# Eleven float32 activations kept per half, one block of down ranks, and fewer identity products in the tail of a four-stage adapter kernel

## The chip, the cores and the metric

The program runs on one core of one Trainium2 chip. A core has a matrix engine (TensorE, PE), a vector engine (VectorE, DVE), an activation engine (ScalarE, ACT), a general engine (GpSimd, POOL), a queue processor that issues most transfers (SyncE, SP) and 16 DMA engines. The metric is the device time of one execution in microseconds (us), as a median of runs. Before the change it was 293.77 us (three runs: 292.32, 293.77, 293.79).

## What is computed

Four residual stages over x of shape (8, 128, 512), so 1024 tokens of width 512, all in float32:

```
x = x + base(x) + 2 * mixture of low-rank experts (8 experts, top 2, rank 16)      # stage 0
x = x + x @ w_eff.T        # w_eff: weight quantized to a codebook, plus a low-rank delta
gate = x @ W_gate.T + 0.5 * B_gate[i] @ (A_gate[i] @ x)       # stage 2, F = 1376, rank 16
up   = x @ W_up.T   + 0.5 * B_up[i]   @ (A_up[i]   @ x)       # i: adapter of the batch element
act  = silu(gate) * up
x = x + act @ W_down.T + 0.5 * B_down[i] @ (A_down[i] @ act)
x = x + A3[k] @ (B3[k] @ x)                                   # stage 3, rank 16, k: adapter
```

The change touches stage 2 (`A_down[i] @ act`, the "down ranks") and stage 3 together with the writing of the result.

## The kernel before

**Layout.** Everything is kept transposed: the width (512 = 4 chunks of 128, index c or o) lies on the partitions, the tokens along the free dimension. The 1024 tokens are two halves of 512 columns; a half is four batch elements of 128 tokens, or two pairs p of 256 columns. PSUM has eight banks of 128 x 512 float32: GATE, UP, TDOWN, SPARE = 0 to 3 and DOWN = 4 to 7, one for each chunk of the output.

**Products in two parts.** A wide product is made of three products in a rounded format (float32r): each operand is split into a high part (a cast by ScalarE, line 688) and a low part (whole less high, by VectorE, line 933), and `three()` multiplies high by high, high by low and low by high (lines 365 to 367). The low-rank projections at lines 471 (gate and up ranks) and 537 (down ranks) are single products in full float32, which the trace records as two entries each.

**Stage 2.** The hidden width 1376 is padded to eleven tiles j of 128. For each half, TensorE goes in an order that is written out by hand: gate(j), up(j), then down(j-1). A gate or an up is 12 wide products and two products with the stacked adapter ranks (line 510); a down is 12 wide products into the four DOWN banks. ScalarE takes silu of the GATE bank (line 848), VectorE multiplies by the UP bank and writes `act` (line 1159, `act_up`), ScalarE casts it (`act_hi`) and VectorE makes `act_lo` (`act_split`). The weights of each tile come in by SP's queue two tiles ahead and are split in the same way.

**Down ranks.** `t_down(h, tiles)` (line 529) multiplies the float32 `act` of each tile, for each batch element, by a 128 x 16 slice of `adr` (line 537) into the TDOWN bank. `act` has `ACTS = 6` slots, so it is run twice in a half: behind up(6) for tiles 0 to 5 (24 products, 48 entries) and behind down(9) for tiles 6 to 10 (20 products, 40 entries). From tile 6 on, `act_up` overwrites a slot and so waits for the casts of the tile that lay there and for the block (`s_td`). The ranks in TDOWN are then split (`z_split`, lines 828 and 1176), spread by two products with a selecting matrix (`t_select`, lines 482 and 483), cast to `td`, and multiplied by B_down (`down_lora`, line 562).

**Tail.** After `down_lora(1)` the second half of stage 3 runs (`last_results`). ScalarE and VectorE split the DOWN banks into `dn_hi` and `dn_lo`. TensorE multiplies y and dn, in high and low parts, by the adapters B3 into the SPARE bank (line 571, 32 products). VectorE masks and scales that (`tm`, line 1187), ScalarE casts it (`t_hi`), VectorE makes `td` out of both (line 1189). Meanwhile TensorE adds y and dn into the result banks by products with the identity (lines 591 and 592): for chunks o = 0 and 2 y and dn (four products each), for o = 1 and 3 dn alone (two each), as VectorE adds y there. Then come the products with A3 and `td` (line 618), two per chunk, chunk by chunk. ScalarE copies o = 0 and 2 to `y`, VectorE adds o = 1 and 3 to `y` (line 1268), and four stores of 256 KB go out.

Of the kernel before, what the change touches and what calls it, by code (L numbers as in the profile page):

```python
# [43 lines left out]


WHOLE = 256
ACTS = 6

GATE, UP, TDOWN, SPARE, DOWN = 0, 1, 2, 3, 4

# [1 line left out]
def program(nc, t):  # L52
    with ExitStack() as ctx:
# [13 lines left out]
        def sem(name):  # L67
# [27 lines left out]
        gated = sb("gated", [P, NB, E, R])  # L95
        gh_hi = sb("gh_hi", [P, TOK], F32R)
        gh_lo = sb("gh_lo", [P, TOK], F32R)
        assert cursor[0] - early_act >= ACTS * H * 4
        early = cursor[0]
        lora1 = sb("lora1", [R1, 2, D])  # L100
        b0_hi = sb("b0_hi", [P, D], F32R)
# [37 lines left out]

        act_hi = sb("act_hi", [P, 2, H], F32R, at=region2 + 16 * KB)  # L140
        act_lo = sb("act_lo", [P, 2, H], F32R, at=region2 + 20 * KB)
        act = sb("act", [P, ACTS, H], at=early_act)
        silu_g = sb("silu_g", [P, 2, H], at=region2 + 28 * KB)

        tg = sb("tg", [P, 2, H], F32R, at=region2)
# [55 lines left out]
                             "v_gh", "v_q", "v_w", "v_w1t"))  # L201
        v_step, a_step, a_n, a_low, v_own, v_idle, a_ident, a_dn, v_dn, a_out = (
            sem(n) for n in ("v_step", "a_step", "a_n", "a_low", "v_own", "v_idle", "a_ident", "a_dn", "v_dn", "a_out"))
        a_z, v_z, a_td, v_zero, v_yf, v_tu, a_tg, a_sel, s_sel, v_tm, v_tl, v_act, v_al, v_wg, v_wd, v_bl, v_out = (
            sem(n) for n in ("a_z", "v_z", "a_td", "v_zero", "v_yf", "v_tu", "a_tg", "a_sel", "s_sel", "v_tm", "v_tl", "v_act", "v_al", "v_wg", "v_wd", "v_bl", "v_out"))

        p_chain, p_one, p_bd, p_a3, p_b3 = (
            sem(n) for n in ("p_chain", "p_one", "p_bd", "p_a3", "p_b3"))
# [7 lines left out]
        def half(h):  # L216
            return slice(h * H, (h + 1) * H)
# [145 lines left out]
        def _(pe):  # L363
# [162 lines left out]
                    pe.wait_ge(v_act, 2 * q + s)  # L526
                gate_or_up(1, UP, s, h, s_u)

            def t_down(h, tiles):
                pe.wait_ge(ld_ad, 16 * NB)  # L530
                pe.wait_ge(v_act, NJ * h + tiles[-1] + 1)
                if h == 1 and tiles[0] == 0:
                    pe.wait_ge(v_z, 3)
                for j in tiles:
                    for b in range(HB):
                        row, cols = b * 2 * R, slice(b * BT, (b + 1) * BT)
                        last = nc.tensor.matmul(ps[row:row + R, TDOWN, cols], adr[:, HB * h + b, j],  # L537
                                                act[:, j % ACTS, cols], start=(j == 0), stop=(j == NJ - 1),
                                                skip_group_check=True, tile_position=(0, row))
                last.then_inc(s_td, 1)  # L540

# [43 lines left out]
            def last_results():  # L585


                banks = (GATE, UP, TDOWN, DOWN)

                def add(o, hi, lo, start):  # L590
                    nc.tensor.matmul(ps[:, banks[o]], ident_r[:], hi, start=start, stop=False, skip_group_check=True)  # L591
                    nc.tensor.matmul(ps[:, banks[o]], ident_r[:], lo, start=False, stop=False, skip_group_check=True)  # L592

                pe.wait_ge(p_b3, 2)
                pe.wait_ge(v_out, KC)
                for c in range(KC):
                    b3_product(1, c, y_hi[:, c, half(1)], y_lo[:, c, half(1)], c == 0, False)
                for c in range(KC):
                    pe.wait_ge(a_dn, c + 1)
                    pe.wait_ge(v_dn, c + 1)  # L600
                    last = b3_product(1, c, dn_hi[:, c], dn_lo[:, c], False, c == KC - 1)
                last.then_inc(s_t3, 1)
                pe.wait_ge(a_ident, 1)
                for o in range(KC):
                    if o % 2 == 0:
                        add(o, y_hi[:, o, half(1)], y_lo[:, o, half(1)], True)
                    add(o, dn_hi[:, o], dn_lo[:, o], o % 2 == 1)
                for o in range(KC):
                    out_three(1, o, banks[o])

            def out_three(h, o, bank):
                if h == 0 and o > 0:
# [9 lines left out]
            for h in range(2):  # L622
# [40 lines left out]
                for j in range(3, NJ):  # L663
                    gate(*at(j), h)
                    up(*at(j), h)
                    if j == ACTS:
                        t_down(h, range(ACTS))
                    down(*at(j - 1))
                    if h == 1 and j == ACTS:
                        out_three(0, 3, SPARE)  # L670
                t_down(h, range(ACTS, NJ))
                if h == 0:
                    down(*at(NJ - 1))
                else:
# [11 lines left out]
        def _(act_e):  # L686
# [129 lines left out]
            def z_split(k):  # L816
                bank = (UP, SPARE, TDOWN, TDOWN)[k]
                rank_rows = 2 * R if k < 2 else R
                act_e.wait_ge(v_zero, 2)
                if k < 2:  # L820
                    act_e.wait_ge(s_ta, k + 1)
                else:
                    act_e.wait_ge(s_td, 2 * (k - 1))
                if k > 0:
                    act_e.wait_ge(s_sel, (0, 2, 4, 5)[k])
                for b in range(HB):
                    rows, cols = slice(b * 2 * R, b * 2 * R + rank_rows), slice(b * BT, (b + 1) * BT)
                    nc.scalar.activation(z_hi[rows, cols], ps[rows, bank, cols], ACT.Copy, scale=0.5).then_inc(a_z, 1)
# [21 lines left out]
            def act_split(q, s):  # L850
                n = 2 * q + s
                act_e.wait_ge(v_act, n + 1)
                if not (isinstance(q, int) and q == 0):
                    act_e.wait_ge(s_d, n - 1)
                cast(act_hi[:, s], act[:, n % NJ % ACTS]).then_inc(a_ah, 1)

            def ranks_hi(k):
                act_e.wait_ge(v_tm, k)
# [49 lines left out]
            for c in range(KC):  # L908
                act_e.wait_ge(s_dn, KC + c + 1)
                cast(dn_hi[:, c], ps[:, DOWN + c]).then_inc(a_dn, 1)  # L910
            ranks_hi(2)
            for o, bank in ((0, GATE), (2, TDOWN)):
                act_e.wait_ge(s_o3, KC + o + 1)
                cast(y[:, o, half(1)], ps[:, bank]).then_inc(a_out, 1)
# [6 lines left out]
        def _(dve):  # L921
# [224 lines left out]
            def act_up(q, s):  # L1146
                n = 2 * q + s
                dve.wait_ge(s_u, n + 1)
                dve.wait_ge(a_silu, n + 1)
                h, j = n // NJ, n % NJ  # L1150
                if j >= ACTS:
                    dve.wait_ge(a_ah, n - ACTS + 1)
                    dve.wait_ge(v_al, n - ACTS + 1)
                    dve.wait_ge(s_td, 2 * h + 1)
                elif h == 1:
                    dve.wait_ge(a_ah, NJ)
                    dve.wait_ge(v_al, NJ)
                    dve.wait_ge(s_td, 2)
                TT(act[:, j % ACTS], silu_g[:, s], ps[:, UP], ALU.mult).then_inc(v_act, 1)  # L1159

            def act_split(q, s):
                dve.wait_ge(a_ah, 2 * q + s + 1)
                dve.wait_ge(v_act, 2 * q + s + 1)
                lo_of(act_lo[:, s], act[:, (2 * q + s) % NJ % ACTS], act_hi[:, s]).then_inc(v_al, 1)

            def whole_result(h, c):
                dve.wait_ge(s_l1[h], c + 1)
# [42 lines left out]
            for h in range(2):  # L1210
# [41 lines left out]
                for j in range(3, NJ):  # L1252
# [2 lines left out]
                    act_split(*at(j))  # L1255
                    if h == 0 or j < NJ - 2:
                        split_wgu(*at(j + 2))
                    if h == 1 and j == ACTS:
                        out_result(0, 3, SPARE)
                z_split(2 + h)  # L1260
            for c in range(KC):
                dve.wait_ge(a_dn, c + 1)
                lo_of(dn_lo[:, c], ps[:, DOWN + c], dn_hi[:, c]).then_inc(v_dn, 1)
            ranks_stacked(2, s_t3, 2, SPARE, 2.0)
            dve.wait_ge(v_yf, 2 * KC)
            for o, bank in ((1, UP), (3, DOWN)):
                dve.wait_ge(s_o3, KC + o + 1)
                TT(y[:, o, half(1)], y[:, o, half(1)], ps[:, bank], ALU.add).then_inc(v_out, 1)
# [128 lines left out]
```

## Time and profile before

| What | Before |
|---|---|
| median of three runs | 293.77 us |
| profiled execution, its own time | 292.29 us |
| its span, first to last instruction | 290.5 us |
| TensorE busy | 284.2 us, 98% |
| VectorE busy | 174.5 us, 60% |
| ScalarE busy | 132.7 us, 46% |
| GpSimd busy | 50.8 us, 17% |
| granted TensorE clock, mean | 1.000 |
| moved by DMA | 34.69 MB, mean 119 GB/s |

The profile is of one execution, whose own time stands in the second line; durations and starts in this document are from it. The time outside the span is 1.79 us. A busy time is the union of an engine's instructions; the products of TensorE are pipelined and their entries overlap, so what one of them costs is read from start to start, not from its length.

### The profile page before, as it was taken

To read this page: it belongs to the slowest core of one execution; us is meant where nothing else is said; L and a number is where in the kernel's file an instruction comes from. 1 tells how busy PE (TensorE), PEld (TensorE's weight loads), DVE (VectorE), ACT (ScalarE), POOL (GpSimd) and SP (SyncE) were. 2 spreads that over 40 slices of the span, in tenths; PEclk is the share of its full clock that TensorE was granted. 3 is DMA by queue.
4 is the path that set the end of the run, shared out by engine and by line. 5 is a ranking of instruction groups with operands and counts; after the bars stand their busy time and mean duration, and the time that the engine had idled before them with its cause. 6 is when DMAs were issued, how large, how long until landed. Compare 5 with 4: busy or idle time off the path is not lost.

```text
span 290.5 us, 4913 instructions
## 1 busy us (share of the span) xinstructions
PE 284.2 (98%) x1555; PEld 232.8 (80%) x1555; DVE 174.5 (60%) x294; ACT 132.7 (46%) x235; POOL 50.8 (17%) x64
## 2 busy tenths in 40 slices
PE   8999999999999999999999999999999999999994
PEld 3698888887888888888888878888788888888783
DVE  5999999968986553335433464957276453342342
ACT  2789878437755444234442354542153433232232
POOL 0201000049997000000000000000699000000000
PEclk9999999999999999999999999999999999999999
DMA  6965232224415434432343332122755424500003
GB/s 157 399 228 177 87 104 63 84 68 132 138 39 184 125 131 144 128 106 83 120 147 128 116 126 66 59 88 76 210 171 192 153 71 144 181 2 1 0 2 144
DMA packets 22220, 34.69 MB, mean 119 GB/s; under 512 B 3700, under 2 KB 12020, under 8 KB 22196
## 3 DMA queue, kind: packets, MB, share of 16 engines
q1 hardware_dynamic: 21092, 34.04, 36.4%
q10 hardware_dynamic: 1104, 0.35, 0.5%
q8 instruction: 13, 0.21, 0.3%
q14 instruction: 11, 0.09, 0.1%
HBM read 32.29 MB, written 2.10 MB: 118 GB/s over the span
## 4 chain that ended last, share of the span: by engine, by line
PE 94%; DMA 3%; SPq 1%; issue 0%; DVE 0%; DVEq 0%
PE ps L365 27%; PE ps L366 26%; PE ps L367 26%; PE ps L510 4%; DMA y<-x_dram 3%; PE ps L393 3%; PE ps L571 2%; PE ps L537 2%; PE ps L562 1%; PE ps L471 1%; PE ps L446 1%; PE ps L618 0%; PE ps L592 0%; PE ps L591 0%; PE ps L483 0%; PE ps L482 0%
## 5 line engine op out<-in xcount | busy, mean ns | idle before, releaser
L365 PE MATMUL ps<-y_hi,wgu_hi 128*128 128x512 f32 x176 | 69.0, 392 | 0.2
L366 PE MATMUL ps<-y_lo,wgu_hi 128*128 128x512 f32 x176 | 68.8, 391 | 0.0
L367 PE MATMUL ps<-y_hi,wgu_lo 128*128 128x512 f32 x176 | 68.5, 389 | 0.0
L1159 DVE TENSOR_TENSOR act<-silu_g,ps 128x512 f32<-128x512 f32 x22 | 15.1, 686 | 59.3 <-PE ps L510 48.4
L688 ACT ACTIVATE act_hi<-act 128x512 fp32r<-128x512 f32 x22 | 13.9, 633 | 63.6 <-DVE act L1159 63.6
L367 PEld LDWEIGHTS ps<-y_hi,wgu_lo 128*128 128x128 f32 x176 | 33.1, 188 | 7.1
L365 PEld LDWEIGHTS ps<-y_hi,wgu_hi 128*128 128x128 f32 x176 | 33.0, 188 | 7.0 <-issue 0.9
L366 PEld LDWEIGHTS ps<-y_lo,wgu_hi 128*128 128x128 f32 x176 | 33.1, 188 | 5.9
L365 PE MATMUL ps<-act_hi,wd_hi 128*128 128x512 f32 x88 | 34.9, 397 | 0.0
L366 PE MATMUL ps<-act_lo,wd_hi 128*128 128x512 f32 x88 | 34.5, 392 | 0.0
L367 PE MATMUL ps<-act_hi,wd_lo 128*128 128x512 f32 x88 | 34.3, 390 | 0.0
L933 DVE TENSOR_TENSOR wgu_lo<-wgu,wgu_hi 128x1024 fp32r<-128x1024 f32 x22 | 29.2, 1326 | 6.0 <-ACT wgu_hi L688 6.0
L848 ACT ACTIVATE silu_g<-ps 128x512 f32<-128x512 f32 x22 | 13.1, 596 | 39.2 <-PE ps L510 39.1
L1312 POOL CAST bd<-bdr 128x512 fp32r<-128x512 f32 x4 | 3.1, 785 | 152.5 <-DMA bdr<-bd_dram 152.4
L933 DVE TENSOR_TENSOR act_lo<-act,act_hi 128x512 fp32r<-128x512 f32 x22 | 15.3, 695 | 14.1 <-ACT act_hi L688 14.0
L688 ACT ACTIVATE wgu_hi<-wgu 128x1024 fp32r<-128x1024 f32 x22 | 23.0, 1046 | 0.0
L933 DVE TENSOR_TENSOR wd_lo<-wd,wd_hi 128x512 fp32r<-128x512 f32 x22 | 15.4, 700 | 11.1 <-ACT wd_hi L688 11.1
L365 PEld LDWEIGHTS ps<-act_hi,wd_hi 128*128 128x128 f32 x88 | 16.5, 188 | 3.7 <-issue 0.8
L367 PEld LDWEIGHTS ps<-act_hi,wd_lo 128*128 128x128 f32 x88 | 16.5, 188 | 3.6
L366 PEld LDWEIGHTS ps<-act_lo,wd_hi 128*128 128x128 f32 x88 | 16.6, 189 | 2.7
L688 ACT ACTIVATE wd_hi<-wd 128x512 fp32r<-128x512 f32 x22 | 13.9, 630 | 9.8 <-DMA wd<-wd_dram 8.4
L1138 DVE SCALAR_TENSOR_TENSOR bl<-bl,consts,blr 128x512 fp32r<-128x512 f32 x22 | 18.0, 820 | 0.0
(158 smaller groups left out, 462.0 us busy)
## 6 DMA issues: line engine op xcount, KB each, us to landing
wgu<-wgu_dram SPq DMA_DIRECT2D x22, 512.0 KB, 3.3
blr<-bgu_dram SPq DMA_DIRECT2D x88, 64.0 KB
wd<-wd_dram SPq DMA_DIRECT2D x22, 256.0 KB, 3.7
y<-x_dram SPq DMA_DIRECT2D x4, 512.0 KB, 8.1
out_dram<-y SPq DMA_DIRECT2D x7, 256.0 KB, 3.3
w<-w_dram SPq DMA_DIRECT2D x2, 512.0 KB, 8.2
w_room<-w_dram SPq DMA_DIRECT2D x2, 512.0 KB, 10.1
bdr<-bd_dram SPq DMA_DIRECT2D x8, 128.0 KB
```

What stands on the lines that cost most here:

```text
L365: nc.tensor.matmul(out, w_hi, r_hi, start=start, stop=False, skip_group_check=True)
L366: nc.tensor.matmul(out, w_hi, r_lo, start=False, stop=False, skip_group_check=True)
L367: return nc.tensor.matmul(out, w_lo, r_hi, start=False, stop=stop, skip_group_check=True)
L393: last = nc.tensor.matmul(out, y[:, c, b * BT:(b + 1) * BT], aw[:, c], start=(c == 0), stop=(c == KC - 1))
L510: last = nc.tensor.matmul(ps[:, bank, p * 2 * BT:(p + 1) * 2 * BT], bl[:, s, p, which], tt[:, h, p * 2 * BT:(p + 1) * 2 * BT], start=False ...
L537: last = nc.tensor.matmul(ps[row:row + R, TDOWN, cols], adr[:, HB * h + b, j], act[:, j % ACTS, cols], start=(j == 0), stop=(j == NJ - 1), ...
L571: last = nc.tensor.matmul(ps[:, SPARE, p * 2 * BT:(p + 1) * 2 * BT], w, v[:, p * 2 * BT:(p + 1) * 2 * BT], start=(start and part == 0 and ...
L688: return nc.scalar.activation(out, in_, ACT.Copy)
L848: nc.scalar.activation(silu_g[:, s], ps[:, GATE], ACT.Silu).then_inc(a_silu, 1)
L933: return TT(out, whole, hi.bitcast(F32), ALU.subtract)
L1138: nc.vector.scalar_tensor_tensor(whole, whole.bitcast(F32), minus_b_lo, blr[:, s].rearrange("p a u f -> p (a u f)"), ALU.mult, ALU.add).th ...
L1159: TT(act[:, j % ACTS], silu_g[:, s], ps[:, UP], ALU.mult).then_inc(v_act, 1)
```

## The change

- `act` has eleven slots of 128 x 512 float32, one for each tile: six where they were, three behind the splits of the gate and up weights, two between `act_lo` and `silu_g`.
- `t_down(h)` is run once in a half, behind down(9), for all eleven tiles: 44 products. It waits for all eleven activations of its half.
- `act_up` waits, in half 1 only, for the two splits of the same tile of half 0 and for half 0's block.
- Tail: the identity products of dn for o = 1 and 3 are gone (eight are left of twelve). VectorE adds the DOWN banks 1 and 3 to `y` in two new instructions (`with_down`), the first ahead of `tm`, the second behind `td`.
- `tm`, `t_hi` and `td` of the last stage are made in two halves of 256 columns, each with its own signal. The products of line 618 run over the first 256 columns of all four chunks and then over the second, and wait for each half.

```diff
-        act = sb("act", [P, ACTS, H], at=early_act)
+        act_a = sb("act_a", [P, 6, H], at=early_act)
+        act_b = sb("act_b", [P, 3, H], at=region + 28 * KB)
+        act_c = sb("act_c", [P, 2, H], at=region2 + 24 * KB)
+        act = [act_a[:, k] for k in range(6)] + [act_b[:, k] for k in range(3)] + [act_c[:, k] for k in range(2)]
...
-            def t_down(h, tiles):
+            def t_down(h):
                 pe.wait_ge(ld_ad, 16 * NB)
-                pe.wait_ge(v_act, NJ * h + tiles[-1] + 1)
-                if h == 1 and tiles[0] == 0:
+                pe.wait_ge(v_act, NJ * (h + 1))
+                if h == 1:
                     pe.wait_ge(v_z, 3)
-                for j in tiles:
+                for j in range(NJ):
...
-                                                act[:, j % ACTS, cols], start=(j == 0), stop=(j == NJ - 1),
+                                                act[j][:, cols], start=(j == 0), stop=(j == NJ - 1),
...
                 pe.wait_ge(a_ident, 1)
-                for o in range(KC):
-                    if o % 2 == 0:
-                        add(o, y_hi[:, o, half(1)], y_lo[:, o, half(1)], True)
-                    add(o, dn_hi[:, o], dn_lo[:, o], o % 2 == 1)
-                for o in range(KC):
-                    out_three(1, o, banks[o])
+                for o in (0, 2):
+                    add(o, y_hi[:, o, half(1)], y_lo[:, o, half(1)], True)
+                    add(o, dn_hi[:, o], dn_lo[:, o], False)
+                pe.wait_ge(p_a3, 4)
+                for p in range(2):
+                    pe.wait_ge(v_tl, 2 + p)
+                    cols = slice(p * 2 * BT, (p + 1) * 2 * BT)
+                    for o in range(KC):
+                        last = nc.tensor.matmul(ps[:, banks[o], cols], a3[:, 2 + p, o * P:(o + 1) * P], td[:, cols],
+                                                start=(o % 2 == 1 and p == 0), stop=True, skip_group_check=True)
+                        if p == 1:
+                            last.then_inc(s_o3, 1)
...
-                    if j == ACTS:
-                        t_down(h, range(ACTS))
                     down(*at(j - 1))
...
-                t_down(h, range(ACTS, NJ))
+                t_down(h)
...
-            ranks_hi(2)
+            for p in range(2):
+                cols = slice(p * 2 * BT, (p + 1) * 2 * BT)
+                act_e.wait_ge(v_tm, 2 + p)
+                cast(t_hi[:, cols], tm[:, cols]).then_inc(a_th, 1)
...
-                if j >= ACTS:
-                    dve.wait_ge(a_ah, n - ACTS + 1)
-                    dve.wait_ge(v_al, n - ACTS + 1)
-                    dve.wait_ge(s_td, 2 * h + 1)
-                elif h == 1:
-                    dve.wait_ge(a_ah, NJ)
-                    dve.wait_ge(v_al, NJ)
-                    dve.wait_ge(s_td, 2)
-                TT(act[:, j % ACTS], silu_g[:, s], ps[:, UP], ALU.mult).then_inc(v_act, 1)
+                if h == 1:
+                    dve.wait_ge(a_ah, j + 1)
+                    dve.wait_ge(v_al, j + 1)
+                    dve.wait_ge(s_td, 1)
+                TT(act[j], silu_g[:, s], ps[:, UP], ALU.mult).then_inc(v_act, 1)
...
-            ranks_stacked(2, s_t3, 2, SPARE, 2.0)
             dve.wait_ge(v_yf, 2 * KC)
+
+            def with_down(o):
+                TT(y[:, o, half(1)], y[:, o, half(1)], ps[:, DOWN + o], ALU.add).then_inc(v_sum, 1)
+
+            with_down(1)
+            dve.wait_ge(s_t3, 2)
+            for p in range(2):
+                cols = slice(p * 2 * BT, (p + 1) * 2 * BT)
+                nc.vector.scalar_tensor_tensor(tm[:, cols], ps[:, SPARE, cols], 2.0, pair_mask[:, cols],
+                                               ALU.mult, ALU.mult).then_inc(v_tm, 1)
+            for p in range(2):
+                cols = slice(p * 2 * BT, (p + 1) * 2 * BT)
+                dve.wait_ge(a_th, 2 + p)
+                nc.vector.scalar_tensor_tensor(td[:, cols], t_hi[:, cols].bitcast(F32), minus_t_lo, tm[:, cols],
+                                               ALU.mult, ALU.add).then_inc(v_tl, 1)
+            with_down(3)
+            dve.wait_ge(v_sum, 2)
```

## Rows read from the trace of the kernel before

**Rows 1.** Page, chain that ended last: shares of the span by engine.

```profile
PE 94%; DMA 3%; SPq 1%; issue 0%; DVE 0%; DVEq 0%
```

**Rows 2.** Timeline, TensorE, half 1, tile 10: start us, busy us, engine, line, operands.

```profile
269.60 0.40 PE L510 MATMUL ps<-tu,bl 128*128 128x256 f32 x2
269.84 0.40 PE L365 MATMUL ps<-act_hi,wd_hi 128*128 128x512 f32 x1
...
270.07 0.40 PE L366 MATMUL ps<-act_lo,wd_hi 128*128 128x512 f32 x1
```

**Rows 3.** Timeline, TensorE, the first block of down ranks of half 1.

```profile
232.97 0.40 PE L510 MATMUL ps<-tu,bl 128*128 128x256 f32 x2
233.29 1.50 PE L537 MATMUL ps<-act,adr 128*16 128x128 f32 x48
...
235.06 0.40 PE L366 MATMUL ps<-act_lo,wd_hi 128*128 128x512 f32 x1
```

**Rows 4.** Timeline, TensorE, the second block of down ranks of half 1.

```profile
272.36 0.39 PE L367 MATMUL ps<-act_hi,wd_lo 128*128 128x512 f32 x1
272.68 1.29 PE L537 MATMUL ps<-act,adr 128*16 128x128 f32 x40
...
274.23 0.39 PE L366 MATMUL ps<-act_lo,wd_hi 128*128 128x512 f32 x1
```

**Rows 5.** Timeline, TensorE, the block of gate and up ranks of half 0.

```profile
67.54 0.39 PE L367 MATMUL ps<-y_hi,w1t_lo 128*128 128x512 f32 x1
67.86 1.08 PE L471 MATMUL ps<-y,agr 128*32 128x128 f32 x32
...
69.20 0.40 PE L366 MATMUL ps<-y_lo,w1t_hi 128*128 128x512 f32 x1
```

**Rows 6.** Timeline, all engines, end of half 1.

```profile
270.04 0.69 DVE L1159 TENSOR_TENSOR act<-silu_g,ps 128x512 f32<-128x512 f32 x1 [4.58 <-PE ps L510]
...
274.38 1.19 DVE L1176 SCALAR_TENSOR_TENSOR z_lo<-ps,z_hi 16x128 fp32r<-16x128 f32 x4 [2.26 <-ACT z_hi L828]
...
276.06 0.39 PE L482 MATMUL ps<-z_hi,sel 128*128 128x512 f32 x1
```

**Rows 7.** Timeline, TensorE, tail.

```profile
277.46 1.18 PE L562 MATMUL ps<-td,bd 128*128 128x256 f32 x8
...
282.31 0.40 PE L591 MATMUL ps<-y_hi,ident_r 128*128 128x512 f32 x1
...
285.12 1.10 PE L618 MATMUL ps<-td,a 128*128 128x256 f32 x8
```

**Rows 8.** Timeline, VectorE, tail.

```profile
278.60 2.48 DVE L933 TENSOR_TENSOR dn_lo<-ps,dn_hi 128x512 fp32r<-128x512 f32 x4 [3.04 <-ACT dn_hi L688]
282.51 0.69 DVE L1187 SCALAR_TENSOR_TENSOR tm<-ps,consts 128x512 f32<-128x512 f32 x1 [1.43 <-PE ps L571]
283.91 0.75 DVE L1189 SCALAR_TENSOR_TENSOR td<-t_hi,consts,tm 128x512 fp32r<-128x512 f32 x1 [0.70 <-ACT t_hi L688]
285.85 1.28 DVE L1268 TENSOR_TENSOR y<-y,ps 128x512 f32<-128x512 f32 x2 [1.19 <-PE ps L618]
```

**Rows 9.** Groups by line and form: busy us, mean ns of one; VectorE and ScalarE.

```profile
L1015 DVE TENSOR_TENSOR gated<-ps,gates 128x256 f32<-128x256 f32 x4 | 1.4, 418 | 0.0
...
L688 ACT ACTIVATE ident_r<-consts 128x128 fp32r<-128x128 f32 x1 | 0.3, 312 | 0.0
```

**Rows 10.** Timeline, ScalarE, tail.

```profile
276.72 0.60 ACT L688 ACTIVATE td<-ps 128x512 fp32r<-128x512 f32 x1 [1.49 <-PE ps L483]
...
283.24 0.63 ACT L688 ACTIVATE t_hi<-tm 128x512 fp32r<-128x512 f32 x1 [3.20 <-DVE tm L1187]
285.55 1.08 ACT L688 ACTIVATE y<-ps 128x512 f32<-128x512 f32 x2 [1.67 <-PE ps L618]
```

**Rows 11.** Timeline, TensorE, early in half 1, between two phases.

```profile
209.29 0.39 PE L367 MATMUL ps<-act_hi,wd_lo 128*128 128x512 f32 x1
...
209.79 0.47 PE L365 MATMUL ps<-y_hi,wgu_hi 128*128 128x512 f32 x1
```

More of the change, by code:

```diff
@@ L46 @@
 WHOLE = 256
-ACTS = 6
 GATE, UP, TDOWN, SPARE, DOWN = 0, 1, 2, 3, 4
@@ L97, in program @@
         gh_lo = sb("gh_lo", [P, TOK], F32R)
-        assert cursor[0] - early_act >= ACTS * H * 4
+        assert cursor[0] - early_act >= 6 * H * 4
         early = cursor[0]
@@ L203, in program @@
             sem(n) for n in ("v_step", "a_step", "a_n", "a_low", "v_own", "v_idle", "a_ident", "a_dn", "v_dn", "a_out"))
-        a_z, v_z, a_td, v_zero, v_yf, v_tu, a_tg, a_sel, s_sel, v_tm, v_tl, v_act, v_al, v_wg, v_wd, v_bl, v_out = (
-            sem(n) for n in ("a_z", "v_z", "a_td", "v_zero", "v_yf", "v_tu", "a_tg", "a_sel", "s_sel", "v_tm", "v_tl", "v_act", "v_al", "v_wg", "v_wd", "v_bl", "v_out"))
+        a_z, v_z, a_td, v_sum, v_zero, v_yf, v_tu, a_tg, a_sel, s_sel, v_tm, v_tl, v_act, v_al, v_wg, v_wd, v_bl, v_out = (
+            sem(n) for n in ("a_z", "v_z", "a_td", "v_sum", "v_zero", "v_yf", "v_tu", "a_tg", "a_sel", "s_sel", "v_tm", "v_tl", "v_act", "v_al", "v_wg", "v_wd", "v_bl", "v_out"))
         p_chain, p_one, p_bd, p_a3, p_b3 = (
@@ L665, in _ @@
                     up(*at(j), h)
-                    if j == ACTS:
-                        t_down(h, range(ACTS))
                     down(*at(j - 1))
-                    if h == 1 and j == ACTS:
+                    if h == 1 and j == 6:
                         out_three(0, 3, SPARE)
-                t_down(h, range(ACTS, NJ))
+                t_down(h)
                 if h == 0:
@@ L822, in z_split @@
                 else:
-                    act_e.wait_ge(s_td, 2 * (k - 1))
+                    act_e.wait_ge(s_td, k - 1)
                 if k > 0:
@@ L854, in act_split @@
                     act_e.wait_ge(s_d, n - 1)
-                cast(act_hi[:, s], act[:, n % NJ % ACTS]).then_inc(a_ah, 1)
+                cast(act_hi[:, s], act[n % NJ]).then_inc(a_ah, 1)
             def ranks_hi(k):
@@ L1163, in act_split @@
                 dve.wait_ge(v_act, 2 * q + s + 1)
-                lo_of(act_lo[:, s], act[:, (2 * q + s) % NJ % ACTS], act_hi[:, s]).then_inc(v_al, 1)
+                lo_of(act_lo[:, s], act[(2 * q + s) % NJ], act_hi[:, s]).then_inc(v_al, 1)
             def whole_result(h, c):
@@ L1257, in _ @@
                         split_wgu(*at(j + 2))
-                    if h == 1 and j == ACTS:
+                    if h == 1 and j == 6:
                         out_result(0, 3, SPARE)
```

## The prediction

> **What bounds the kernel now.** I read the table of busy time first, where TensorE (PE) stands at 98%. A busy PE alone proves nothing, so the chain of the work that ended last comes next: 94% of it is PE, and most of the rest is the first load of x and the last store [rows 1]. So the only time that counts is time in PE's queue, except in the tail, where PE runs out of products and VectorE (DVE), ScalarE (ACT) and the store take over. The third view is PE's timeline around the places that the diff touches: is the product behind the edit late because PE was still streaming, or because it waited? In the body it was streaming. In the tail I laid the timelines of PE, DVE and ACT beside each other.
>
> **Part 1: one block of down ranks per half instead of two.** The same 44 float32 products run in each half; they are recorded as 88 entries, before as 48 and 40. The work stays, so what can be saved is what a block costs once. I measure a block by how much it pushes back the second product behind it, from start to start. Ordinary spacing comes from [rows 2]: a pair L510 takes 269.60 to 269.84, 0.24 us, and the next product 0.23. The block of 48: 232.97 to 235.06 is 2.09, less 0.24 and 0.23, so 1.62 us [rows 3]. The block of 40: 272.36 to 274.23 is 1.87, less 0.46, so 1.41 [rows 4]. A block of nearly the same kind (weights of 32 columns, not 16) with 32 entries, the gate and up ranks at L471: 67.54 to 69.20 is 1.66, less 0.46, so 1.20 [rows 5]. The three lie on a line: 0.21 us per eight entries, 0.0263 each, and a fixed part of 1.41 - 40 x 0.0263 = 0.36 us. A block of 88 then costs 0.36 + 2.31 = 2.67 us against 1.62 + 1.41 = 3.03: **0.36 us per half, 0.72 in all**. No block of over 48 entries is in the trace, so this is extrapolated. The lower bound counts only what lies outside the block's own entry: 1.41 - 1.29 = 0.12 us per half [rows 4], 0.24 in all. I take the line, because three blocks of different length lie on it, and PE is the bound at both places, so all of it reaches the end.
>
> The wait that DVE loses at tile 6 (the first product of silu and up that overwrote a slot, behind the first block) was not on the path: PE works for a whole gate and up phase before it needs that tile. Costed at nothing; the cover is those 24 wide products. The joined block waits for all eleven activations, as the second block did: the last is written at 270.04 + 0.69 = 270.73, PE gets there at 272.68, 1.95 us later [rows 4, 6]. If that cover were gone, all of down(9), which lies between, would have to be gone. Behind the block in PE's queue stands down(10), then in half 1 the selecting product at 276.06; it needs z_lo, which ends at 274.38 + 1.19 = 275.57 [rows 6]. Both move with the end of the block, so this slack of 0.49 us stays. The waits of DVE in half 1 for the slots of half 0 (its splits and its down ranks) are for things finished a tile or more earlier: nothing. No DMA and nothing of SP's or POOL's queue is moved past anything in the body; the loads of the tiles behind tile 6 merely lose the 1.62 us that the first block gave them and get the same as all other tiles.
>
> **Part 2: four of twelve identity products go.** They run from 282.31 until the first L618 at 285.12: 2.81 us, 0.234 each [rows 7]. Four fewer are 0.94 us, so PE would be ready for L618 at 282.31 + 8 x 0.234 = 284.19. The old td ended at 283.91 + 0.75 = 284.66 [rows 8], so with td in one piece PE would now wait for it; the halves decide.
>
> **Part 3: the ranks of the last stage in halves.** No instruction here has 256 columns in the trace of before, except by likeness. DVE: a tensor_tensor of 128x256 takes 0.418 against 0.68 for 512 [rows 8, 9], 0.27 less. So tm takes 0.42 a half, and td 0.75 - 0.27 = 0.48. ACT: a cast of 128 columns takes 0.312 and one of 512 takes 0.63 [rows 9, 10]; a third of the way between is 0.42. Instructions in a row start before the last one has ended: four dn_lo took 2.48 us together at 0.68 each, which is a spacing of 0.60 and an overlap of 0.07 [rows 8]. The hop from DVE to ACT and back is 0.04 (tm ends 283.20, t_hi starts 283.24) [rows 8, 10]; from ACT to PE it is 277.46 - 277.32 = 0.14 [rows 7, 10]. Then:
> tm0 282.51 to 282.93, tm1 282.86 to 283.28; t_hi0 282.97 to 283.39, t_hi1 283.32 to 283.74; td0 283.43 to 283.91, td1 283.84 to 284.32. PE can take td0 from 284.05 and is ready at 284.19; it comes to the second halves four products of 0.12 later, 284.66, and td1 is there from 284.46. Margins of 0.14 and 0.20 us: **PE stays the bound, by little**.
>
> At this place a rule of the Trainium skill speaks against the change: "VectorE: DVE Perf Modes", section on the TRN2 errata, says that each instruction on SBUF pays a fixed extra latency, so that many small tiles pay it many times, and advises tiles of 512 elements or more. The row of 0.418 for half of the columns shows such a fixed part of about 0.15, and the trace agrees [rows 9]. Followed as advice it would keep td whole, and L618 would start at 284.66 + 0.14 = 284.80, 0.61 later than I forecast; the fixed part is paid here beside other work.
>
> **Part 4: the two sums of y and down on DVE, and the new order of L618.** with_down(1) falls into DVE's idle time between 281.08 and 282.51: 0.69 us in 1.43 [rows 8]. with_down(3) follows td1, 284.25 to 284.94. What is queued behind it is the result of o=1. The new order runs all first halves, then all second halves, so o=1 is complete with the sixth product instead of the fourth. Old: the fourth starts at 285.12 + 3 x 0.117 = 285.47 and DVE follows at 285.85, 0.38 later. New: the sixth starts at 284.19 + 0.59 = 284.78, DVE at 285.16, so with_down(3) is done 0.22 earlier and costs nothing. The last DVE instruction follows 0.61 later and takes 0.68: 286.45. Old end: 285.85 + 1.28 = 287.13 [rows 8]. **Gain 0.69 us**: 0.94 from the products, less 0.24 for two places lost in the order. The store behind it is the same (290.5 - 287.13 = 3.37 us). ACT's two results come at 284.97 and 285.51 against 285.55 and 286.09 [rows 10], never last. Bounds of the tail: nothing (halves as dear as wholes, below) and 0.94.
>
> **Sum.** 0.72 + 0.69 = 1.41 us, 0.48%. The profiled execution took 292.29 (span 290.5 and 1.79 around it): 290.88 after. The three runs are 292.32, 293.77 and 293.79, so the profiled one was at the low level, and the spread of one kernel is as large as my gain. Against the median: 293.77 - 1.41 = **292.4**.
>
> **Rivals.**
> A (the forecast, 0.56): as summed, 290.9 at the profile's level; own range 1.2 to 1.65 less.
> B (0.12): joining saves only what lies outside the entry. Gain 0.24 + 0.69 = 0.93, 292.8. For it: nothing shows a block of 88. Against: the line through three blocks.
> C (0.14): the wait for td takes the place of the four products. If half instructions cost as much as whole ones, td0 comes at 284.66 and td1 at 285.34; PE starts the second halves at 285.48 and the sixth product at 285.60, DVE writes from 285.98 to 287.27, 0.14 after the old end. The tail gains nothing and 0.72 - 0.14 = 0.58 remains: 293.2. For it: margins of only 0.14 and 0.20. Against: [rows 9]. It decides from an excess of about 0.2 us on the path through td.
> D (0.10): more than the sum. In half 1 one gate starts 0.50 us behind the product before it instead of 0.23 (209.29 to 209.79), since ACT had stood at a load of wd with that silu behind it: 0.27 us [rows 11]. If shifted loads make this vanish, the gain is 1.68, 292.1. Against: this stretch hangs on the start of half 1, and moves with it.
> E (0.05), slower than before: five of eleven activation tiles now lie at new addresses, beside the weights' splits and beside silu's tile. If PE read its moving operand there at half the rate, each of the 40 entries of a half on these tiles would cost 0.0263 more: 2.1 us in both halves, 0.7 slower in all, 294.5. It turns slower from 1.41 / 80 = 0.018 us per entry. The trace shows 0.23 us spacing for all wide products whatever region they read, which speaks against it. The accesses of ACT and DVE to these tiles lie under two phases of PE.
> Left over: 0.03.
> That the change doesn't do what it says: it does; the diff runs the same products once.
>
> **How the numbers follow.** Range 290.6 to 293.6: the low end is the profiled execution less the upper bounds (292.29 - 0.72 - 0.94), since the median may fall at that level; the high end is the median less the lower bounds (293.77 - 0.24 = 293.5), and a little for noise. This leaves out E and the rest. About 0.5% (1.47 us) is what a measurement of this kernel can tell from no change, and my sum lies just under it: of A 0.29 falls above and 0.27 within, of B 0.02 and 0.10, of C 0.01 and 0.13, of D 0.08 and 0.02, of E 0.02 within and 0.03 slower, of the rest 0.01 in each. Faster 0.41, same 0.55, slower 0.04.
>
> **What would show each step.** Part 1: one block of 88 entries per half, its push on the second product behind it 2.67 us (3.03 would be no saving), and DVE no longer waiting for PE L537. Part 2: eight identity products, L618 1.87 us after the first. Part 3: DVE and ACT instructions of 128x256 at 0.42 and 0.48, and no gap on PE before L618. Part 4: with_down(3) ended before the sixth L618; the last DVE instruction ends 4.1 us after the start of the first identity product, not 4.8. I am wrong if PE stands before L618, if entries on the moved tiles are longer, or if a load is late behind tile 6.

## The result, and the profile after

| | before | changed kernel |
|---|---|---|
| median of 20 runs each | 292.78 us | 291.41 us |
| lowest and highest | 292.15, 294.49 | 290.70, 292.62 |
| profiled execution, its span | 292.29, 290.5 | 292.09, 290.3 |
| TensorE, VectorE, ScalarE busy | 284.2, 174.5, 132.7 | 283.9, 176.6, 132.7 |

The ratio of the times is 0.9951 (95% interval 0.9939 to 0.9963): 1.37 us less by the medians, 0.49% by the ratio. The forecast was 1.41 less. It was counted from a median of three runs, 293.77 us; twenty runs of the kernel before have 292.78, and so the forecast time of 292.4 is 1.0 us high.

The two profiled spans differ by 0.2 us only. One execution of each is not enough here, so I compare stages: how long a stretch takes, from its own start. The view first is the timeline of TensorE around the one block of half 1 (start us, busy us, engine, line, operands).

```profile
271.42 0.39 PE L369 MATMUL ps<-act_hi,wd_lo 128*128 128x512 f32 x1
271.74 1.50 PE L539 MATMUL ps<-act_a,adr 128*16 128x128 f32 x48
273.06 0.84 PE L539 MATMUL ps<-act_b,adr 128*16 128x128 f32 x24
273.71 0.62 PE L539 MATMUL ps<-act_c,adr 128*16 128x128 f32 x16
...
274.60 0.39 PE L368 MATMUL ps<-act_lo,wd_hi 128*128 128x512 f32 x1
```

The 88 entries stand in three rows, as they read three tiles. 271.42 to 274.60 is 3.18, less 0.46: the block pushes back the second product behind it by 2.72 us, in half 0 too. Before it was 1.62 and 1.41 [rows 3, 4]. That is **0.31 us per half, 0.62 in all**. The entries on the moved tiles `act_b` and `act_c` have no other spacing: 273.06 to 273.71 for 24 is 0.027 each, as 271.74 to 273.06 for 48 is.

The tail on TensorE: eight identity products in 1.87 us and no gap before the last products.

```profile
282.69 0.40 PE L593 MATMUL ps<-y_hi,ident_r 128*128 128x512 f32 x1
...
284.32 0.39 PE L594 MATMUL ps<-dn_lo,ident_r 128*128 128x512 f32 x1
284.56 1.11 PE L614 MATMUL ps<-td,a 128*128 128x256 f32 x8
```

The same stretch on VectorE and on ScalarE, and, from the groups by form, what halves cost (busy us, mean ns of one):

```profile
281.38 0.68 DVE L1272 TENSOR_TENSOR y<-y,ps 128x512 f32<-128x512 f32 x1
282.89 0.76 DVE L1278 SCALAR_TENSOR_TENSOR tm<-ps,consts 128x256 f32<-128x256 f32 x2 [0.83 <-PE ps L573]
283.80 0.88 DVE L1283 SCALAR_TENSOR_TENSOR td<-t_hi,consts,tm 128x256 fp32r<-128x256 f32 x2 [0.15 <-ACT t_hi L694]
284.60 0.68 DVE L1272 TENSOR_TENSOR y<-y,ps 128x512 f32<-128x512 f32 x1
285.54 1.28 DVE L1289 TENSOR_TENSOR y<-y,ps 128x512 f32<-128x512 f32 x2 [0.27 <-PE ps L614]
```

```profile
283.35 0.75 ACT L694 ACTIVATE t_hi<-tm 128x256 fp32r<-128x256 f32 x2 [2.93 <-DVE tm L1278]
285.35 1.08 ACT L694 ACTIVATE y<-ps 128x512 f32<-128x512 f32 x2 [1.25 <-PE ps L614]
286.47 0.35 ACTq L925 DMA_DIRECT2D out_dram<-y  x1
```

```profile
L1283 DVE SCALAR_TENSOR_TENSOR td<-t_hi,consts,tm 128x256 fp32r<-128x256 f32 x2 | 0.9, 482 | 0.2 <-ACT t_hi L694 0.2
L1278 DVE SCALAR_TENSOR_TENSOR tm<-ps,consts 128x256 f32<-128x256 f32 x2 | 0.8, 420 | 0.8 <-PE ps L573 0.8
L694 ACT ACTIVATE t_hi<-tm 128x256 fp32r<-128x256 f32 x2 | 0.8, 419 | 2.9 <-DVE tm L1278 2.9
```

td ends at 283.80 + 0.88 = 284.68, 1.99 after the first identity product. VectorE ends at 286.82, 4.13 after it; before, 287.13 - 282.31 = 4.82 [rows 7, 8]. VectorE won 0.69. But the program ended 290.3 - 282.69 = 7.61 after the first identity product, before 290.5 - 282.31 = 8.19: **the tail is 0.58 shorter**, not 0.69.

Blocks and tail make 1.20 us. The profiled spans differ by only 0.2 because of two places that the change does not touch. In the changed kernel's execution the first gate had its rank products (L510, now L512) at 76.09 instead of 75.34, 0.75 late, and the block of gate and up ranks of half 1 pushed by 1.69 instead of 1.36, 0.33 more. 0.75 + 0.33 - 0.62 - 0.04 (the stall of [rows 11] was 0.23, not 0.27) - 0.58 = -0.16.

### The profile page after: what moved, and what is told of

Same layout as the page of the kernel before. It is cut to its first block, busy times and chain, and to the rows that moved or that the text cites. A ratio compares the mean times of both kernels' runs of the same rounds, so it can differ in the third digit from the quotient of the medians.

```text
span 290.3 us, 4900 instructions
## 1 busy us (share of the span) xinstructions
PE 283.9 (98%) x1551; PEld 232.5 (80%) x1551; DVE 176.6 (61%) x298; ACT 132.7 (46%) x236; POOL 48.9 (17%) x64
## 4 chain that ended last, share of the span: by engine, by line
PE 91%; DVE 5%; ACT 2%; issue 0%; DVEq 0%; ACTq 0%
PE ps L367 25%; PE ps L368 25%; PE ps L369 24%; PE ps L512 3%; PE ps L395 3%; PE ps L378 2%; PE ps L573 2%; PE ps L539 2%; DVE y_lo L942 1%; PE ps L385 1%; DVE bl L1147 1%; DVE y L1173 1%; DVE wgu_lo L942 1%; ACT y_hi L694 1%; PE ps L564 1%; PE ps L448 1%
## 5 line engine op out<-in xcount | busy, mean ns | idle before, releaser
L694 ACT ACTIVATE act_hi<-act_a 128x512 fp32r<-128x512 f32 x12 | 7.6, 632 | 28.4 <-DVE act_a L1164 28.4
L1147 DVE SCALAR_TENSOR_TENSOR bl<-bl,consts,blr 128x512 fp32r<-128x512 f32 x22 | 19.3, 875 | 0.0
L1164 DVE TENSOR_TENSOR act_a<-silu_g,ps 128x512 f32<-128x512 f32 x12 | 8.2, 684 | 17.2 <-PE ps L512 17.1
L1164 DVE TENSOR_TENSOR act_b<-silu_g,ps 128x512 f32<-128x512 f32 x6 | 4.1, 688 | 22.8 <-PE ps L512 22.8
```

Of the source, the lines that this page charges most:

```text
L694: return nc.scalar.activation(out, in_, ACT.Copy)
L1147: nc.vector.scalar_tensor_tensor(whole, whole.bitcast(F32), minus_b_lo, blr[:, s].rearrange("p a u f -> p (a u f)"), ALU.mult, ALU.add).th ...
L1164: TT(act[j], silu_g[:, s], ps[:, UP], ALU.mult).then_inc(v_act, 1)
```

## The experiments

All are edits of the changed kernel unless said otherwise. "Push" is how much a block sets back the second product behind it. "Tail" is counted from the start of the first identity product: to TensorE's first L618 (L614 and so on in the edited files), to the end of VectorE and of ScalarE, and to the end of the span. Ratios are to the kernel before, with 95% intervals, and their width of 0.24 to 0.4% is 0.7 to 1.2 us, so most verdicts rest on the stages. Each ratio is to runs of the kernel before that were made beside it: their median is 292.78 us for "changed", 292.85 for the four rows from "join only" to "chunk order", 292.82 for the four from "three blocks" to "both of these", and 293.12 for the last three and "changed, again". Spans are given to 0.1 us, so the last number is good to 0.05, and a difference of two of them to 0.1.

| kernel | median us | ratio | pushes per half, us | tail: L618, VectorE, ScalarE, end |
|---|---|---|---|---|
| before | 292.78 | 1 | 1.62, 1.41 | 2.81, 4.82, 4.32, 8.19 |
| changed | 291.41 | 0.9951 (0.9939 to 0.9963) | 2.72 | 1.87, 4.13, 3.74, 7.61 |
| changed, again | 292.22 | 0.9968 (0.9955 to 0.9980) | 2.72 | 1.87, 4.13, 3.75, 7.60 |
| join only | 292.59 | 0.9984 (0.9967 to 1.0001) | 2.72 | 2.80, 4.82, 4.31, 8.16 |
| tail only | 292.16 | 0.9971 (0.9955 to 0.9986) | 1.62, 1.41 | 1.87, 4.15, 3.76, 7.65 |
| td whole | 292.34 | 0.9991 (0.9976 to 1.0006) | 2.72 | 2.49, 4.83, 4.44, 8.36 |
| chunk order | 291.70 | 0.9963 (0.9948 to 0.9978) | 2.72 | 2.14, 4.24, 3.74, 7.60 |
| three blocks | 293.17 | 1.0016 (0.9999 to 1.0033) | 0.75, 1.19, 1.41 | 1.87, 4.13, 3.74, 7.64 |
| ranks earlier | 291.44 | 0.9937 (0.9917 to 0.9957) | 2.72 | 1.87, 4.13, 3.75, 7.67 |
| odd first | 291.83 | 0.9959 (0.9943 to 0.9974) | 2.72 | 1.86, 4.01, 3.87, 7.76 |
| both of these | 291.69 | 0.9956 (0.9938 to 0.9974) | 2.72 | 1.87, 4.01, 3.86, 7.76 |
| wd first | 291.77 | 0.9949 (0.9931 to 0.9968) | 2.72 | 1.87, 4.13, 3.74, 8.02 |
| early table | 291.35 | 0.9940 (0.9919 to 0.9961) | 2.72 | 1.86, 4.13, 3.74, 7.62 |
| all four | 290.74 | 0.9914 (0.9894 to 0.9933) | 2.72 | 1.87, 4.02, 3.88, 8.09 |

**1. Join only, and tail only.** The first is the changed kernel with `last_results`, `ranks_hi(2)` and `ranks_stacked(2, ...)` of before; the second is the kernel before with the new tail (short form):

```diff
 # join only
-                for o in (0, 2):
-                    add(o, y_hi[:, o, half(1)], y_lo[:, o, half(1)], True)
-                    add(o, dn_hi[:, o], dn_lo[:, o], False)
+                for o in range(KC):
+                    if o % 2 == 0:
+                        add(o, y_hi[:, o, half(1)], y_lo[:, o, half(1)], True)
+                    add(o, dn_hi[:, o], dn_lo[:, o], o % 2 == 1)
+                for o in range(KC):
+                    out_three(1, o, banks[o])
```

> One block of down ranks per half with eleven slots, but the tail of the kernel before. Theory T (a block of float32 products costs TensorE a fixed 0.31 to 0.36 us once, and the tail is a separate gain): the block of 88 entries pushes the second product behind it by 2.72 us instead of 1.62 + 1.41 = 3.03, so 0.62 us less than before over both halves, and the tail as before: from the first identity product to the end of the last VectorE instruction 4.82 us. Against the changed kernel it is then 0.7 us slower. Rival R1 (the head of the program is changed too, by other placement of tiles: the changed kernel's profile was 1.08 us late by t = 80): the head comes out late by about 1 us here as well and the total is 0.4 us above before.

> The kernel before with the new tail alone. T: the two blocks of down ranks as before (1.62 and 1.41 us), first identity product to end of the last VectorE instruction 4.13 us instead of 4.82; 0.69 us less than before. Together with the join alone (0.62) that makes the measured 1.37. R2 (the two parts share their gain, because the end of the down ranks sets the tail): this one gives clearly more or less than 0.69, and the two alone do not add up to 1.37.

Each stage moves only with its own edit: 2.72 with the join, the tail of 7.65 with the new tail, and neither does anything to the other. The times, 0.16% and 0.29% less, add up to 0.45% and agree with 0.62 and 0.58 us (0.21% and 0.20%) within their intervals, no better: by its time alone "join only" can't be told from no change. The head speaks against R1: the first rank products stood at 75.41 in the kernel with the body of before and at 76.10 in "join only", but at 75.33 in "td whole" and 75.36 in "early table", which both have the joined blocks.

**2. Three blocks per half.**

```diff
-                last.then_inc(s_td, 1)
+                if tiles[-1] == NJ - 1:
+                    last.then_inc(s_td, 1)
...
                     up(*at(j), h)
+                    if j == 4:
+                        t_down(h, range(0, 2))
+                    if j == 7:
+                        t_down(h, range(2, 6))
                     down(*at(j - 1))
...
-                t_down(h)
+                t_down(h, range(6, NJ))
```

> The changed kernel with its eleven slots, but the down ranks in three blocks per half: tiles 0 and 1 behind up(4), tiles 2 to 5 behind up(7), tiles 6 to 10 behind down(9); the same 44 products, 16, 32 and 40 entries. T (a fixed cost per block, about 0.0265 us per entry): the pushes on the second product behind a block are 0.78, 1.20 and 1.41 us, 3.39 in all against 2.72, so 0.67 per half and 1.34 us in all above the changed kernel. R4 (the gain of joining came from VectorE no longer waiting for a block or for slots, not from the number of blocks): the total stays with the changed kernel, within 0.3 us.

The timeline of TensorE at the two added blocks of half 1:

```profile
216.44 0.40 PE L512 MATMUL ps<-tu,bl 128*128 128x256 f32 x2
216.76 0.63 PE L539 MATMUL ps<-act_a,adr 128*16 128x128 f32 x16
...
217.66 0.40 PE L368 MATMUL ps<-act_lo,wd_hi 128*128 128x512 f32 x1
...
243.52 0.40 PE L512 MATMUL ps<-tu,bl 128*128 128x256 f32 x2
243.84 1.07 PE L539 MATMUL ps<-act_a,adr 128*16 128x128 f32 x32
...
245.18 0.40 PE L368 MATMUL ps<-act_lo,wd_hi 128*128 128x512 f32 x1
```

1.22 - 0.47 = 0.75 and 1.66 - 0.47 = 1.19 us. With 1.41, 1.62 and 2.72 that is five lengths of one kind on one line: 0.31 us + 0.0274 us per entry (16: 0.75, 32: 1.19, 40: 1.41, 48: 1.62, 88: 2.72). The kernel was slower than the changed one by 0.65% of the time before, 1.9 us, with an uncertainty of over 0.5; the pushes say 2 x (3.35 - 2.72) = 1.26. VectorE waits for no slot and for no early block here, so R4 falls: what a block costs once is the gain. Which property of the block costs it (full float32, weights of 16 columns, or 128 moved columns between products of 512) no run tells apart.

**3. td in one piece.**

```diff
-            for p in range(2):
-                ... tm[:, cols] ... td[:, cols] ...
+            nc.vector.scalar_tensor_tensor(tm[:], ps[:, SPARE], 2.0, pair_mask, ALU.mult, ALU.mult).then_inc(v_tm, 1)
+            dve.wait_ge(a_th, 2)
+            nc.vector.scalar_tensor_tensor(td[:], t_hi[:].bitcast(F32), minus_t_lo, tm[:], ALU.mult, ALU.add).then_inc(v_tl, 1)
```

> The changed kernel with tm, t_hi and td in one piece of 512 columns again, the order of the last products and the two sums of VectorE kept. T: td ends 2.35 us after the start of the first identity product and TensorE, free after 1.87, waits for it until 2.49; the last VectorE instruction ends at 4.75 instead of 4.13, the total 0.62 us above the changed kernel. R3 (halves cost as much as they bring, the rule of one large tile): L618 starts at the same 1.87 to 2.0 and the total does not move by more than 0.1.

Its timeline of TensorE shows the wait that was forecast for whole tiles, and nothing for halves:

```profile
283.78 0.40 PE L594 MATMUL ps<-dn_lo,ident_r 128*128 128x512 f32 x1
284.63 1.18 PE L614 MATMUL ps<-td,a 128*128 128x256 f32 x8 [0.46 <-DVE td L1275]
```

L618 starts 2.49 after the first identity product, to the hundredth; VectorE ends at 4.83, not at 4.75 as expected. The end comes 8.36 - 7.61 = 0.75 later by the rounded spans, and ScalarE's last result, which is read to 0.01, 4.44 - 3.74 = 0.70 later. Without the halves, dropping four products would have made the tail 0.1 to 0.2 longer than before (8.36 against 8.19, ScalarE 4.44 against 4.32), because the new order brings each chunk's result later (ScalarE's first after five products, not after two). The halves are what turns the dropped products into time, and R3 falls.

**4. Chunk by chunk.** The loop over o outside, the wait for both halves in front:

```diff
+                pe.wait_ge(v_tl, 3)
+                for o in range(KC):
+                    for p in range(2):
+                        ...
+                    last.then_inc(s_o3, 1)
```

> The changed kernel, but the last products run chunk by chunk as before, so that they wait for both halves of td, while VectorE gets o=1 after the fourth product. T: start 2.15 us after the first identity product instead of 1.87 (a wait of 0.28), 0.24 gained by the order; the last VectorE instruction ends at 4.16 instead of 4.13, the total within 0.05 of the changed kernel. Rival: TensorE takes up to 0.2 longer to answer a late signal than to a standing one, then 0.2 slower.

TensorE waits 0.27 and starts at 2.14, as expected; VectorE ends 0.11 later than in the changed kernel, not 0.03. Yet the end stands at 7.60. So VectorE's end does not set the program's.

The stores show what does. SP issues three: behind ScalarE's first result (chunk 0), VectorE's first (1) and VectorE's last (3). ScalarE issues the fourth behind its own second result (2). In the changed kernel these are SP's three issues, then the last of them and its time to landing, then the stretch in which the stores move (start and end, length, busy time of PE, PEld, DVE, ACT and POOL, granted clock, share of the time that the 16 DMA engines were busy, GB/s):

```profile
285.98 1.31 SPq L360 DMA_DIRECT2D out_dram<-y  x3
L360 SPq DMA_DIRECT2D out_dram<-y x1: 428/428/428, 286.9 to 286.9; - x1
DMA to landing us min/median/max: 3.1/3.1/3.1
286.80:289.60 2.80, 0.00 (x0) 0.00 (x0) 0.03 (x1) 0.00 (x0) 0.00 (x0) 1.00 0.98 375
```

ScalarE's own store is issued at 286.47 and lands 2.8 later, at 289.3. SP's last is issued at 286.86 and lands at 289.9, so it is the last to land. For 2.80 us the DMA engines are busy 98% of the time: the four stores are one stream, which starts with the first of them, right behind ScalarE's first result. From the issue of the first store to the landing of the last 3.9 us pass in all fourteen profiles, whether the last is issued 1.00 us behind the first (before, "join only", "chunk order") or 0.85 to 0.88 (all others). What VectorE gains on the last store, that store waits in the stream. With chunk by chunk the first store is issued 3.28 us after the first identity product (286.38 - 283.10), in the changed kernel 3.29 (285.98 - 282.69), and so the end stays. No run moved the first store alone, so this is read from rows and not tested by itself.

**5. Two edits that beat the changed kernel on paper: ranks earlier, odd chunks first.**

```diff
 # ranks earlier (half 1)
+                        for o in range(KC):
+                            if o == KC - 1:
+                                t_down(h)
+                            last = down_part(*at(j - 1), o)
...
-                        if o == KC - 1:
+                        if o == KC - 2:
                             pe.wait_ge(a_silu, 2 * NJ)
 # odd first; the counts that the readers wait for follow
-                    for o in range(KC):
+                    for o in (1, 0, 3, 2):
```

> The changed kernel, but in half 1 the block of down ranks runs ahead of the last chunk of down(9) and the selecting products ahead of the third chunk of down(10), each 0.69 us earlier in TensorE's queue. T: td is there 0.69 us earlier, so the 0.25 us for which TensorE stands before down_lora(1) go, and nothing else moves: total 0.25 us less than the changed kernel. Rival: the selecting products, with the same distance of 2.2 us behind the block as before, start to wait for z_lo, or the split of the last activation comes late: no gain.

> The changed kernel with the last products in the order o = 1, 0, 3, 2 in each half, so that VectorE, which ends last, gets its first result after the fifth product instead of the sixth. T: the last VectorE instruction ends 4.01 us after the first identity product starts instead of 4.13, total 0.12 us less. Rival: ScalarE's second result and its store, now 0.12 later, or the order of the stores take the place: no gain.

> Both: the block earlier in half 1 and the odd chunks first. T: 0.25 + 0.12 = 0.37 us less than the changed kernel, 1.74 us less than before (0.6%). Rival: one of the two does not pay where the other is made.

In the first, ScalarE's td and the products that wait for it, and TensorE's last wide product:

```profile
276.08 0.60 ACT L702 ACTIVATE td<-ps 128x512 fp32r<-128x512 f32 x1 [1.49 <-PE ps L485]
```

```profile
277.02 0.39 PE L369 MATMUL ps<-act_hi,wd_lo 128*128 128x512 f32 x1
277.24 1.12 PE L564 MATMUL ps<-td,bd 128*128 128x256 f32 x8
```

The spacing is 0.22 where it was 0.48 (the changed kernel: 277.35 to 277.83): the 0.26 of standing are gone, with nothing in their place. Its ratio is lower by 0.14%, which its interval cannot prove. In the second VectorE ended 0.12 earlier as forecast, at 4.01, ScalarE 0.13 later, and the end of the program 0.15 later by the rounded spans: its rival held. Both together show the same two things, so the 0.37 us expected of them did not come: 0.26 were gained and some 0.13 lost, and the ratio of 0.9956 is no lower than the changed kernel's.

**6. What varied: wd first, early table, all four.**

```diff
 # wd first, SP's queue, half 1 (its loop written out)
                 if h == 1:
+                    load_wd(3, (n0 + 3) // 2, (n0 + 3) % 2)
                     load_bd_a3(1)
 # early table, ScalarE
             quant_add(1, 2, 3)
+            nc.scalar.activation(early_silu[:], slog[:], ACT.Silu)
             w1t_split(2)
```

> The changed kernel itself once more, as the base for the runs beside it. T: about 1.4 us below before; the blocks of 88 push by 2.72 again and the tail takes 4.13; what differs from the first profile is the time before the first gate product, the push of the gate and up ranks of half 1 (1.2 to 1.7) and the stall behind the late load of wd in half 1 (0 to 0.9), which varied from execution to execution in all kernels so far.

> The changed kernel with SP's queue in half 1 issuing the load of wd for tile 3 ahead of the eight loads of the adapters of the down and last stages, no longer behind them (SP's loop over tiles of half 1 is written out for that). T: wd of tile 3 lands some 10 us earlier, silu of tile 3 is not held, and the stall of 0.2 to 0.9 us (mean 0.5 over ten profiles) at about t = 210 goes: total 0.3 to 0.6 below the changed kernel. Rival: the gate of that stretch waits for something else that is as late (the splits of the next tile's weights), and the stall stays.

> The changed kernel with one more ScalarE instruction, silu of 16 columns into a tile that nobody reads, after the last quantizing instruction, so that the table load of 1.28 us in front of the first silu happens while ScalarE waits for TensorE's transposes. T: the first silu starts 1.28 us earlier, the block of gate and up ranks of half 1 pushes by 1.2 us in every execution, no longer by up to 1.7: 0 to 0.5 us below the changed kernel, about 0.3. Rival: the table load falls on the path of the last transposed weights and the first gate comes later.

> All four together: down ranks earlier in half 1 (0.25), odd chunks first (0.12), wd first (0.5), table load early (0.3): about 1.2 us below the changed kernel, 2.5 us below before (0.9%).

TensorE in the second profile of the changed kernel, at the two places:

```profile
79.16 1.08 PE L473 MATMUL ps<-y,agr 128*32 128x128 f32 x32
80.72 0.47 PE L367 MATMUL ps<-y_hi,wgu_hi 128*128 128x512 f32 x1 [0.49 <-ACT silu_g L854]
...
209.87 0.39 PE L369 MATMUL ps<-act_hi,wd_lo 128*128 128x512 f32 x1
210.81 0.47 PE L367 MATMUL ps<-y_hi,wgu_hi 128*128 128x512 f32 x1 [0.55 <-ACT silu_g L854]
```

And in the kernels "early table" and "wd first", each at its place:

```profile
78.66 1.08 PE L474 MATMUL ps<-y,agr 128*32 128x128 f32 x32
79.67 0.50 PE L368 MATMUL ps<-y_hi,wgu_hi 128*128 128x512 f32 x1
```

```profile
209.87 0.39 PE L375 MATMUL ps<-act_hi,wd_lo 128*128 128x512 f32 x1
210.10 0.39 PE L373 MATMUL ps<-y_hi,wgu_hi 128*128 128x512 f32 x1
```

Both waits are for a silu of ScalarE: once behind a table load of 1.28 us, once behind the cast of a weight tile whose load SP issues at 204.21, after the eight adapter loads. With the table early the push was 1.20, with wd early the spacing 0.23, in "all four" as well. In the other twelve profiles the stall near 210 was 0.19 to 0.89 us. "wd first" has a term that its expectation lacked: its tail ended at 8.02 and that of "all four" at 8.09, 0.3 to 0.4 later than in their siblings, with the same work in it; both have SP's loop written out. The stores are not the reason: they take the same 3.9 us, in "wd first" from 285.46 to 289.4. The rest lies behind the last landing, 0.8 us to the end of the span, where the changed kernel has 0.4. What costs it there no run tells.

"Changed, again" was 0.9 us below before, where 1.4 was expected. Against it, "wd first" was lower by 0.19% (0.6 us, expected 0.3 to 0.6), "early table" by 0.28% (0.8 us, expected 0 to 0.5) and "all four" by 0.54% (1.6 us, expected 1.2). Each of these ratios is uncertain by 0.13 to 0.21%: the first gain is not proven by it, the second barely, the third is. "All four" is the fastest kernel: 2.5 us or 0.86% below before, as expected.

## Why the prediction was right, and where it was off

The measured 1.37 us lies close to the forecast of 1.41, the change stays within 0.5%, to which the forecast gave 0.55, and case A is the one that happened. Part of this is luck. The interval of the ratio, 0.9939 to 0.9963, has the 0.5% mark inside it. And by stages the change is worth 0.62 + 0.58 = 1.20 us against 0.72 + 0.69: both parts brought about 0.1 us less than forecast. The rest, 0.17 up to 1.37, is smaller than the 0.5 us by which the ratios of two series of the same kernel differ (0.9951 and 0.9968), and is not explained.

- **Part 1, the joined block**: the mechanism is right, and PE was the bound. The size was off: the fixed part is 0.31 us, not 0.36. The term mis-sized is the slope, 0.0263 per entry, read from three pushes with 0.01 of rounding over 16 entries and carried 40 entries further; it measured 0.0274, and 88 entries 2.72 instead of 2.67.
- **VectorE's waits at tile 6, the wait for all eleven activations, the loads**: nothing, as costed. The block began at 271.74, and nothing was late behind tile 6.
- **Parts 2 and 3, identity products and halves**: 1.87 us, 0.420, 0.482 and 0.419 us for the halves, td 1.99 after the first identity product (forecast 284.32 - 282.31 = 2.01). No gap. The "td whole" run shows the other branch, 2.49, as forecast. The rule of the Trainium skill ("VectorE: DVE Perf Modes", section on the TRN2 errata) that many small tiles pay a fixed extra latency many times agrees with the trace: tm took 2 x 0.420 us in halves and 0.69 in one piece, 0.15 less than the two halves. Its advice of 512 elements or more would have cost 0.70 us here, because the two halves of three instructions overlap on two engines.
- **Part 4, the order and the sums**: VectorE's end at 4.13 (forecast 4.14) and with_down(3) ahead of the sixth product. The step that failed is "The store behind it is the same", with ScalarE's results "never last". The store did not stay the same: from VectorE's last result to the end it was 3.37 us before and 3.48 in the changed kernel, and 3.34 to 3.75 in the twelve profiles without SP's written-out loop, while from **ScalarE's** last result it was 3.85 to 3.92 in all twelve. ScalarE won 4.32 - 3.74 = 0.58, and so did the tail: 0.94 from the products, less three places of 0.12 in the order, where VectorE lost two. I had computed ScalarE's results rightly (0.58 earlier) and then looked at the later of the two engines and not at the stores. ScalarE's first result starts the first of four stores, and together they keep the DMA engines busy to the end (experiment 4). So the term to take from the tail was ScalarE's 0.58, not VectorE's 0.69.
- **Rivals**: B is excluded by the pushes; C by the missing gap; D's stall was 0.23 in the first profile and 0.71 in the second, so it is neither removed nor made by the change; E by the spacing of 0.027 on the moved tiles.

## What to carry to other kernels

- A block of another kind of product in TensorE's stream costs something once, besides its entries: here 0.31 us per float32 block between wide float32r products. Find it by a line through blocks of different length, and distrust its second digit.
- Removing products that hide a chain on other engines pays only if the chain is shortened in the same edit; work out when the chain's result comes before counting the products.
- At the end of a program ask which result starts the stores and whether they then keep the DMA engines busy, not which engine ends last. And where one kernel's runs spread by as much as the gain, compare stages from their own start.

## What the runs showed that was not expected

- The end of the program followed ScalarE's results within 0.07 us in twelve profiles, though VectorE always ended 0.14 to 0.5 us later. The last store took 2.9 to 3.1 us to land, the longer the sooner it was issued behind the first.
- Most of the spread between executions that the profiles show in the body has two places: the push of the gate and up ranks of half 1 (1.20 to 1.74 us, always 1.20 with silu's table loaded early) and the stall behind the late load of wd (0.19 to 0.89 us, 0 with that load issued first). The start of the first wide product also varied, 18.44 to 19.22 us.
- Writing out SP's loop of half 1 went with a tail that was 0.3 to 0.4 us longer, in both kernels that had it, all of it behind the landing of the last store.
